# Half rounds for the count groups of a graph layer on one core

## What was changed

The packed words hold the number of chunk pairs behind the head instead of the number of rounds. Each engine works out from it how many whole rounds there are, and where the number is odd one pair follows the loop. It gives up the two slots of the round that it leaves empty at once. The fields grow from 6 bits to 7, so one packing step becomes a shift and an or, and the test for long windows (counts past 12 bits) adds one to each field before its mask.

```diff
-FIELD = 14
+FIELD = 15
+TURNS = 7
...
-                step(dve.tensor_scalar(win[:, 4, 0:CHUNKS_E // RCH - 1], unit_m[:, 1, RCH:CHUNKS_E:RCH], wcol[:, 4:5], None,
+                further = (CHUNKS_E - RCH) // PAIR
+                step(dve.tensor_scalar(win[:, 4, 0:further], unit_m[:, 1, RCH:CHUNKS_E:PAIR], wcol[:, 4:5], None,
...
             def tail_rows_of(w):
                 t = w // WPT
                 done = SPLIT_ROUNDS if w == 0 else 0
-                tails = split[0] if w == 0 else dve.snap(tail_rounds(words[w // 2], FIELD * (w % 2) + 8))
-                last = dve.snap(turn[0] + tails)
-                with dve.If(tails > done):
+                field = split[0] if w == 0 else dve.snap(tail_field(words[w // 2], FIELD * (w % 2) + 8))
+                whole = dve.snap(field >> 1)
+                end = dve.snap((field + 1) >> 1)
+                with dve.If(field > 2 * done):
                     first = dve.snap(first_chunk(w) + RCH - turn[0] * RCH)
-                    with dve.Fori(turn[0] + done, last) as r:
-                        for u in range(PAIRS):
-                            dve.wait_ge(tail_free, r * PAIRS + (u + 1))
-                            pair_rows(w, TAIL + PAIR * u, chunk_at(r * RCH + first, PAIR * u)).then_inc(tail_ready, 1)
-                turn[0] = last
-                with dve.If(counts_have_low(words[2 * t] | words[2 * t + 1], LONG_FIRST)):
+                    half = dve.snap(turn[0] + whole)
+                    with dve.If(whole > done):
+                        with dve.Fori(turn[0] + done, half) as r:
+                            for u in range(PAIRS):
+                                dve.wait_ge(tail_free, r * PAIRS + (u + 1))
+                                pair_rows(w, TAIL + PAIR * u, chunk_at(r * RCH + first, PAIR * u)).then_inc(tail_ready, 1)
+                    with dve.If(end > whole):
+                        dve.wait_ge(tail_free, half * PAIRS + 1)
+                        pair_rows(w, TAIL, chunk_at(half * RCH + first, 0)).then_inc(tail_ready, PAIRS)
+                turn[0] = dve.snap(turn[0] + end)
+                with dve.If(counts_have_low((words[2 * t] + ONE_BOTH) | (words[2 * t + 1] + ONE_BOTH), LONG_FIRST)):
...
             def count_window(w):
-                tails = tails_of(w) if w else split
-                end = pe.snap(turn[0] + tails)
-                with pe.If(tails > done):
...
+                field = tails_of(w) if w else split
+                whole = pe.snap(field >> 1)
+                end = pe.snap((field + 1) >> 1)
+                with pe.If(field > 2 * done):
+                    half = pe.snap(turn[0] + whole)
+                    with pe.If(whole > done):
...
+                    with pe.If(end > whole):
+                        pe.wait_ge(tail_ready, half * PAIRS + 1)
+                        pair_counts(w, TAIL).then_inc(tail_free, PAIRS)
+                turn[0] = pe.snap(turn[0] + end)
                 head_counts(w, PAIRS - 1).then_inc(a_done, 1)
...
-                        with pe.If(counts_have_low(rounds[d], LONG_MASK)):
+                        with pe.If(counts_have_low(rounds[d] + ONE_EACH, LONG_MASK)):
```

More of the change, by code:

```diff
@@ L65 @@
 HIGH_BITS = 12
-LONG = (2 ** HIGH_BITS - 1) // (RCH * UK)
-LONG_MASK = sum(((63 // LONG) * LONG) << (6 * n) for n in range(WPT))
-LONG_FIRST = sum(((63 // LONG) * LONG) << (FIELD * n + 8) for n in range(2))
+LONG = 16
+assert (RCH + PAIR * (LONG - 2)) * UK < 2 ** HIGH_BITS
+ONE_EACH = sum(1 << (TURNS * n) for n in range(WPT))
+ONE_BOTH = sum(1 << (FIELD * n + 8) for n in range(2))
+LONG_BITS = (2 ** TURNS - 1) // LONG * LONG
+LONG_MASK = sum(LONG_BITS << (TURNS * n) for n in range(WPT))
+LONG_FIRST = sum(LONG_BITS << (FIELD * n + 8) for n in range(2))
 LN_EPS = 1e-5
@@ L166, in gnn_mix_ffn_kernel @@
         wrow = at("wrow", [1, 2, NWIN], F32, E0 + 12768)
-        wpack = at("wpack", [1, 2, NT], F32, E0 + 13088)
+        wpack = at("wpack", [1, 2, NT], I32, E0 + 13088)
         wflo = at("wflo", [1, NWIN], I32, E0 + 13184)
@@ L381, in load_rounds, with tail_field @@
         def load_rounds(eng, d):
-            return eng.value_load(wreg[0:1, 0, d:d + 1], min_val=0, max_val=2 ** (6 * WPT) - 1)
-        def tail_rounds(word, shift):
-            return (word >> shift) & 63
+            return eng.value_load(wreg[0:1, 0, d:d + 1], min_val=0, max_val=2 ** (TURNS * WPT) - 1)
+        def tail_field(word, shift):
+            return (word >> shift) & (2 ** TURNS - 1)
         def counts_have_low(word, mask):
@@ L984, in window_rounds @@
                 step(dve.tensor_tensor(wcol[:, 4:5], wcol[:, 2:3], wcol[:, 3:4], ALU.subtract))
-                step(dve.tensor_scalar(win[:, 4, 0:CHUNKS_E // RCH - 1], unit_m[:, 1, RCH:CHUNKS_E:RCH], wcol[:, 4:5], None,
+                further = (CHUNKS_E - RCH) // PAIR
+                step(dve.tensor_scalar(win[:, 4, 0:further], unit_m[:, 1, RCH:CHUNKS_E:PAIR], wcol[:, 4:5], None,
                                        ALU.is_le))
-                step(dve.tensor_reduce(wcol[:, 5:6], win[:, 4, 0:CHUNKS_E // RCH - 1], AX_X, ALU.add))
-                step(dve.tensor_scalar(wcol[:, 6:7], wcol[:, 5:6], -float(RCH), float(CHUNKS_E - RCH), ALU.mult, ALU.add))
+                step(dve.tensor_reduce(wcol[:, 5:6], win[:, 4, 0:further], AX_X, ALU.add))
+                step(dve.tensor_scalar(wcol[:, 6:7], wcol[:, 5:6], -float(PAIR), float(CHUNKS_E - RCH), ALU.mult, ALU.add))
                 dve.tensor_tensor(wcol[:, 3:4], wcol[:, 3:4], wcol[:, 6:7], ALU.min).then_inc(e_win, 1)
@@ L995, in windows_out @@
                 for n in (0, 1):
-                    dve.scalar_tensor_tensor(out=wpack[0:1, n, :], in0=rounds[:, 2 * n + 1, :], scalar=2.0 ** 6,
+                    dve.scalar_tensor_tensor(out=wpack[0:1, n, :], in0=rounds[:, 2 * n + 1, :], scalar=2.0 ** TURNS,
                                              in1=rounds[:, 2 * n, :], op0=ALU.mult, op1=ALU.add)
@@ L999, in windows_out @@
                                               op0=ALU.mult, op1=ALU.add))
-                dve.scalar_tensor_tensor(out=wreg[0:1, 0, :], in0=wpack[0:1, 1, :], scalar=2.0 ** 12,
-                                         in1=wpack[0:1, 0, :], op0=ALU.mult, op1=ALU.add)
+                dve.tensor_scalar(wpack[0:1, 1, :], wpack[0:1, 1, :], 2 * TURNS, None, ALU.logical_shift_left)
                 fields = wflo[0:1, :].rearrange("p (d q) -> p q d", q=WPT)
@@ L1005, in windows_out @@
                 step(last)
+                dve.tensor_tensor(wreg[0:1, 0, :], wpack[0:1, 1, :], wpack[0:1, 0, :], ALU.bitwise_or)
                 for n in (0, 1):
@@ L1106, in split_tails @@
             def split_tails():
-                return dve.snap(tail_rounds(words[0], 8)), dve.snap(first_chunk(0) + RCH)
+                return dve.snap(tail_field(words[0], 8)), dve.snap(first_chunk(0) + RCH)
             def split_rows(k):
                 tails, first = split
-                with dve.If(tails > k):
+                with dve.If(tails > 2 * k + 1):
                     for u in range(PAIRS):
@@ L1444, in tails_of @@
             def tails_of(w):
-                return pe.snap(tail_rounds(rounds[w // WPT], 6 * (w % WPT)))
+                return pe.snap(tail_field(rounds[w // WPT], TURNS * (w % WPT)))
             def split_counts(k):
-                with pe.If(split > k):
+                with pe.If(split > 2 * k + 1):
                     for u in range(PAIRS):
@@ L1456, in count_window @@
                 done = 0 if w else SPLIT_ROUNDS
-                tails = tails_of(w) if w else split
-                end = pe.snap(turn[0] + tails)
-                with pe.If(tails > done):
[L1460 to L1464, removed]
+                field = tails_of(w) if w else split
[4 more added lines that the diff above has]
+                    with pe.If(whole > done):
+                        with pe.Fori(turn[0] + done, half) as r:
+                            for u in range(PAIRS):
+                                pe.wait_ge(tail_ready, r * PAIRS + (u + 1))
+                                pair_counts(w, TAIL + PAIR * u).then_inc(tail_free, 1)
+                    with pe.If(end > whole):
+                        pe.wait_ge(tail_ready, half * PAIRS + 1)
+                        pair_counts(w, TAIL).then_inc(tail_free, PAIRS)
+                turn[0] = pe.snap(turn[0] + end)
                 head_counts(w, PAIRS - 1).then_inc(a_done, 1)
```

## What the kernel has to compute

```python
msg_sum = segment_sum(x[src], dst, 1250)          # 20000 edges, sorted by dst
deg = segment_sum(ones, dst, 1250)
neigh = msg_sum / maximum(deg, 1)
h = leaky_relu(x @ W_self + neigh @ W_neigh + b)  # then each row by its norm
x = x + gnn(layernorm(x)) + linear_attention(layernorm(x))
x = x + ffn(layernorm(x))                         # ternary weights, silu(gate) * up
```

## The kernel as it stood

| | us |
|---|---|
| time, median of 3 (lowest, highest) | 485.55 (484.99, 485.57) |
| the profiled execution's own time | 486.72 |
| its span in the trace | 484.9 |
| TensorE busy | 455.0 (94%) |
| VectorE busy | 398.8 (82%) |
| ScalarE busy | 326.5 (67%) |

### Its profile

How to read it: one execution, slowest core, us unless ns; L and a number is a source line. 1 busy time by engine, 2 the same in 40 slices (tenths; PEclk the granted TensorE clock), 3 DMA queues, 4 the chain that set the end, 5 groups by cost and what they waited for, 6 DMA issues and landing times.

```text
span 484.9 us, 9375 instructions
## 1 busy us (share of the span) xinstructions
PE 455.0 (94%) x2648; PEld 384.7 (79%) x2648; DVE 398.8 (82%) x967; ACT 326.5 (67%) x783; POOL 178.8 (37%) x172
## 2 busy tenths in 40 slices
PE   2999999999899899999999999989999999999994
PEld 2878788789776577778877778878999999999983
DVE  5847835367797889997888888799999999999986
ACT  5286564623347868877888886368877887778761
POOL 2309500710400000000000000006899999999994
PEclk9999999999999999999999999999999999999997
DMA  8975342110024323332222220211011111100005
GB/s 305 363 251 188 93 132 67 47 41 1 1 89 108 100 66 99 99 101 67 67 67 70 79 63 29 83 34 55 2 32 34 34 33 33 34 11 3 1 0 212
DMA packets 34025, 38.73 MB, mean 80 GB/s; under 512 B 2350, under 2 KB 23246, under 8 KB 33968
## 3 DMA queue, kind: packets, MB, share of 16 engines
q1 hardware_dynamic: 33696, 37.69, 24.5%
q10 hardware_dynamic: 272, 0.36, 0.2%
HBM read 31.16 MB, written 6.89 MB: 78 GB/s over the span
## 4 chain that ended last, share of the span: by engine, by line
PE 71%; DVE 13%; ACT 5%; issue 5%; DMA 2%; DVEq 2%; SPq 1%
PE ps L1330 25%; PE ps L1620 20%; PE ps L1636 10%; PE ps L1426 5%; PE ps L1548 4%; DMA x_sb<-in_x 2%; DVE key_hot L1086 2%; PE ps L1346 1%; PE ps L1320 1%; PE ps L1480 1%; DVE lo_hot L1082 1%; PE ps L1417 1%; SPq L430 1%; DVE stats L897 1%; ACT w_h L594 1%
## 5 line engine op out<-in xcount | busy, mean ns | idle before, releaser
L566 POOL TENSOR_TENSOR up_s<-gate_s,up_s 128x512 f32<-128x512 f32 (+2 forms) x33 | 36.1, 1094 | 196.4 <-DVE up_s L1258 196.4
L1620 PE MATMUL ps<-xnT_h,t_w 128*128 128x384 f32 (+2 forms) x264 | 94.1, 357 | 1.2 <-DVE gate_s L1258 0.9
L1620 PE MATMUL ps<-xnT_l,t_w 128*128 128x384 f32 (+2 forms) x264 | 92.7, 352 | 0.0
L1330 PE MATMUL ps<-w_h,xnT_h 128*128 128x512 f32 (+1 forms) x160 | 66.8, 418 | 5.4 <-ACT ps L753 3.6
L575 POOL TENSOR_TENSOR accT<-down_s,accT 128x512 f32<-128x512 f32 (+2 forms) x62 | 68.0, 1099 | 10.0 <-ACT down_s L817 8.9
L1082 DVE TENSOR_TENSOR lo_hot<-iota,edge 125x256 f16<-125x256 f16 x122 | 51.5, 422 | 20.5 <-PE ps L1426 10.2
L1258 DVE SCALAR_TENSOR_TENSOR gate_s<-ps,sc,gate_s 128x512 f32<-128x512 f32 (+2 forms) x99 | 64.1, 648 | 1.1 <-ACT gate_s L817 0.5
L1258 DVE SCALAR_TENSOR_TENSOR up_s<-ps,sc,up_s 128x512 f32<-128x512 f32 (+2 forms) x99 | 64.0, 646 | 0.0
L1330 PE MATMUL ps<-w_l,xnT_h 128*128 128x512 f32 (+1 forms) x160 | 63.8, 399 | 0.0
L1330 PE MATMUL ps<-w_h,xnT_l 128*128 128x512 f32 (+1 forms) x160 | 63.5, 397 | 0.0
L1086 DVE TENSOR_SCALAR key_hot<-iota,edge 125x320 f16<-125x320 f16 x244 | 62.4, 299 | 0.1
(11 more groups left out here) (158 smaller groups left out, 987.4 us busy)
## 6 DMA issues: line engine op xcount, KB each, us to landing
piece<-in_L_ffn_w_gate SPq DMA_DIRECT2D x11, 256.0 KB, 3.9
piece<-in_L_ffn_w_up SPq DMA_DIRECT2D x11, 256.0 KB, 3.5
piece<-in_L_ffn_w_down SPq DMA_DIRECT2D x11, 256.0 KB, 3.8
raw_f<-in_L_ffn_w_gate SPq DMA_DIRECT2D x11, 256.0 KB, 2.8
raw_f<-in_L_ffn_w_up SPq DMA_DIRECT2D x11, 256.0 KB, 2.9
ternary_gate_up<-t_out SPq DMA_DIRECT2D x22, 128.0 KB, 3.0
raw_f<-in_L_ffn_w_down SPq DMA_DIRECT2D x11, 256.0 KB, 3.1
tb_w<-ternary_gate_up SPq DMA_DIRECT2D x11, 256.0 KB, 2.8
```

The source lines that it names most:

```text
L566: pool.tensor_tensor(up_s[:, full_of(t) % 3, 0:w], gate_s[:, full_of(t) % 2, 0:w], up_s[:, full_of(t) % 3, 0:w], ALU.mult).then_inc(hid_re ...
L1330: last = pe.matmul(out_, lhs(ql), rhs(qr), start=(n == 0 and not onto), stop=(n == 3 * len(pairs) - 1), skip_group_check=onto)
L1620: last = pe.matmul(group_rows(t, slot), t_w[:, j % 3, part, n, :], xnT[q][:, n, c0:c1], start=(q == 0), stop=(q == 1))
```

## Forecast, written ahead of the run

It took TensorE to bound the neighbour projection, and VectorE the output projection's first windows and the node-tile loop. 485.5 - 3.7 + 7 = 488.8 us, stated as 488.2 us because some steps hide; range 483.2 to 492.0 us.

## On the chip

The kernel now needs 1.0% more time.

The kernel took 490.46 us (median of 6 runs, 490.31 to 490.85) against 485.55 us before: ratio 1.0101, 95% interval 1.009 to 1.0112, so 4.9 us slower. The profiled execution took 490.4 us.

A forecast was written before the change was run, and what follows sets the result against it.

The forecast's parts named there:

- one later: Beside the loop over node tiles: one thin round later on may save another 0.5 us.
- square-root thinning: Beside the neighbour projection: edges thin out as the square root, so windows 5 to 12 need only half their round.
- Neighbour projection: TensorE never idles and ends this stage; a dropped pair is worth 0.27 us, 8 x 0.27 = 2.2 us saved.
- The last step: Beside the neighbour projection: TensorE's own added register steps hide behind its matmuls, so they cost nothing there.
- Output projection: TensorE waits for VectorE's tiles; odd pairs in windows 0 and 2 save 1.5 us, added steps take back perhaps 0.5 us.
- Loop over node tiles: Five more VectorE register steps per empty window, about 0.35 us in each of some 20 windows: 7 us lost.
- 3.7 us gained: Neighbour projection, output projection and one thin round beside the loop together gain 3.7 us.
- a little hidden: Some added register steps hide behind waits for TensorE and ScalarE, so 488.2 us rather than 488.8 us.

## Looking back

### Why the forecast of slower was right, and its reason mostly wrong

The forecast was 488.2 us, slower; the kernel took 490.46 us against 485.55 us. The direction and the range held, but the mechanism was another one: that the two came out alike was luck. In what follows a window is 32 of the 1250 destinations, a pair is two chunks of edges (one lo_hot tile, two count matmuls), a whole round is two pairs, and an odd pair is the half round that the change lets a window end on.

**The main cause.** The running total of rounds is a register sum over all windows before. The build doesn't keep it, as the trace shows by the growth from window to window: each window that has a further round works the whole sum out anew, inside the branch that needs it. Before the change one fused register operation per window did that on TensorE, 0.09 us in window 4 and 15 ns more in each next one, 0.18 us in windows 10 and 11. Since the words now hold pairs, each term is a field, an addition and a shift: at the odd pairs of windows 6 to 11 TensorE ran three to five operations of about 0.2 us (0.6 to 1.0 us in a window), VectorE 0.8 to 1.3 us. With the totals written in as numbers on both engines, and all else of the change kept, the kernel took 484.06 us: 6.4 us less. With the sum kept and the odd pair taken out it took 489.37 us.

**Windows.** The forecast expected odd pairs in windows 0, 2, 5 to 12 and one later. Eighteen count matmuls went (244 to 226), nine pairs: the odd counts are in windows 2, 6 to 12 and 15. The square-root thinning was right, two windows were misjudged.

**Neighbour projection.** The forecast: TensorE ends this stage, each dropped pair saves 0.27 us, 2.2 us in all, and added register steps hide behind its matmuls. The size of a pair was right: with the totals as numbers a window took 3.82 us instead of 4.11, and the stage 39.2 us instead of 41.3, the 2.2 us of the forecast. The last step failed, and it is the step that decided the outcome. The stage grew by 2.9 us, because the register work runs on TensorE's sequencer and delays the matmuls behind it. Before, in window 5, it ran from 181.1 to 182.0 us while matmuls already queued executed until 182.6 us, and the counts followed without a gap. After, in window 11, it ran from 207.6 to 209.9 us while the queued work ended at 209.1 us. TensorE idled 0.29 us in window 6 and 0.84 us in window 11, 3.4 us over six windows. The stretch behind this stage, up to the first node tile, grew by 1.3 us, and with the totals as numbers by 0.2 us. The Trainium skill's page "Perfetto Trace Analysis", section Sequencer Loop, says that the sequencer pushes engine instructions into a queue and carries out control instructions itself; the trace agrees, and the 3.4 us are the price when the second takes longer than the first lasts.

VectorE was close behind: with TensorE alone rid of the sum the kernel still took 487.63 us, with VectorE alone rid of it 488.69 us. A dropped pair saved VectorE 0.77 us, and its own sum took 0.8 to 1.3 us at each odd pair.

**Output projection.** The forecast saw odd pairs in windows 0 and 2 and a net gain of 1.0 us. Only window 2 has one, and the stretch grew by 0.3 us.

**Loop over node tiles.** The forecast put five more register steps into every empty window and 7 us on the chain. This term failed: the stretch grew by 1.5 us. An empty window runs hardly any of the new steps, since most of them too were moved into the branch that it skips; the trace has one more, of 0.08 us, in one window of every four. What grew besides is the jump over that branch. It took 0.19 to 0.21 us to the next instruction or about 0.5 us; in the 26 empty windows behind window 12 it was long five times before the change and ten times after. With the sum gone from VectorE alone the stretch was 0.4 us over before, with seven long jumps. With it gone from TensorE alone it stayed at 1.5 us, with ten, in the same windows as in the changed kernel; VectorE's code is the same in these two. That the length of the skipped code makes a jump long fits, but wasn't tried by itself. Nor does the count alone settle the time: with the totals as numbers in the kernel before one jump was long, and the stretch was 0.15 us longer than before. The Trainium skill's page "Advanced Engine Details and Errata", section Control Flow Timing, gives about 108 ns for a compare and branch. Here a branch of VectorE that jumped took 0.18 us at least to the next instruction and one that didn't jump 0.07 to 0.11 us, and the measurement decides.

**The sum.** Forecast: 3.7 us gained, 7 us lost, a little hidden. Measured in the trace: the gain never reached the end, and the loss of the neighbour projection took the place of the loop's. Two wrong terms left a total 2.3 us too low.

**What stays open.** The front of the program, ahead of the place where the words are packed, was about 1.5 us shorter in the traces of all five kernels with the new words (the changed kernel and four of the trials) than in the two with the old ones: the copy that starts the packing (wrow) began at 107.0 to 107.1 us against 108.5 and 108.7 us. The first loads of x took longer to land in those two (5.4 to 5.5 us against 4.8 in the changed kernel), but whether that is the reason no run shows. It favours the new words in every comparison with the old ones. And whether half rounds are worth anything once the sum is gone wasn't settled: with the totals as numbers the kernel took 484.06 us with half rounds and 484.54 us in the kernel before, and the intervals of the two ratios overlap (0.9954 to 0.9979, 0.9965 to 0.9985). The shorter front stands on the side of the half rounds there; against them stands the lower clock in the one trace of that run, where the output projection took 27.4 us instead of 25.8.

### What to carry to other kernels

A register sum that ran on from window to window was not stored by being named here: read in the trace how many register operations stand at its use, and whether they grow from one use to the next. Saving work on an engine that is full pays only while its sequencer stays ahead; compare the register steps between two groups of instructions with the work that is queued in front of them. A stage with the main engine at 100% and the second at 90% (26.0 and 23.5 of 26 us here before the change) has little room for register work on either.

### What the runs showed of the hardware

- A fused register operation took from 37 to 285 ns, and where a sum grew by one term from window to window, 15 ns more each time; a plain one took 36 ns on TensorE and about 45 ns on VectorE, with 0.08 to 0.10 us from the start of one to the next.
- TensorE's sequencer ran about 1.5 us ahead of its matmuls in the neighbour projection: the register steps began at 181.1 us in window 5 of the kernel before, with work queued to 182.6 us, and at 207.6 us in window 11 of the changed kernel, with work queued to 209.1 us. Register work that lasted 0.9 us was hidden, of the 2.3 us in window 11 all but 0.84 us.
- In the loop over node tiles a branch on VectorE that jumped took 0.2 us or 0.5 us to its next instruction, hardly anything between. Which jumps were long was the same, window for window, in two kernels with the same VectorE code.
- At a granted clock of 0.51 a 512-column matmul followed the one before after 0.43 us, at full clock after 0.23 us.
